# Two attention stages in one program block, no statistics of results, results sent out by sequence

**Profile.** One profiled execution on the slowest core, in us unless ns is written; L12 is line 12 of the kernel. 1 busy time (PEld: TensorE's weight loads), 2 busy tenths in 40 slices (PEclk: granted clock), 3 DMA queues, 4 the chain that ended last, 5 costly groups with the idle time before them and its releaser, 6 DMA issues. The chain is left out here.

```text
span 1196.9 us, 28144 instructions
## 1 busy us (share of the span) xinstructions
PE 1010.4 (84%) x9206; PEld 825.0 (69%) x9206; DVE 902.5 (75%) x2564; ACT 751.8 (63%) x2800; POOL 245.6 (21%) x467
## 2 busy tenths in 40 slices
PE   3999967578999975676999978999998995798885
PEld 3788854246777753555777758999997984576663
DVE  4888868886888868996777755666655886789994
ACT  2887887577788867886767754112212543688884
POOL 2233210002222212333222310000001122233331
PEclk8999998858999997888999998999998997899998
DMA  7330000000000000004222000000000100000002
GB/s 240 110 129 18 14 1 1 1 9 15 15 13 9 14 2 1 0 0 106 73 81 73 13 2 1 1 0 0 0 1 19 28 28 1 1 2 0 0 1 71
DMA packets 44428, 32.67 MB, mean 27 GB/s; under 512 B 16184, under 2 KB 43456, under 8 KB 44352
## 3 DMA queue, kind: packets, MB, share of 16 engines
q1 hardware_dynamic: 44352, 31.72, 8.9%
HBM read 23.32 MB, written 2.10 MB: 21 GB/s over the span
## 5 line engine op out<-in xcount | busy, mean ns | idle before, releaser
L807 ACT ACTIVATE L1a_pr<-L1a_scores,L1a_nm 128x128 f32<-128x128 f32 x256 | 93.1, 418 | 13.5 <-DVE L1a_nm L884 13.5
L807 ACT ACTIVATE L2a_pr<-L2a_scores,L2a_nm 128x128 f32<-128x128 f32 x256 | 90.8, 393 | 5.4 <-DVE L2a_nm L884 5.4
L807 ACT ACTIVATE L3f_pr<-L3f_scores,L3f_nm 128x128 f32<-128x128 f32 x256 | 90.0, 384 | 3.5 <-DVE L3f_nm L884 3.5
L807 ACT ACTIVATE L0a_pr<-L0a_scores,L0a_nm 128x128 f32<-128x128 f32 x256 | 90.8, 393 | 1.9 <-DVE L0a_nm L884 1.9
L807 ACT ACTIVATION_READ_ACCUMULATOR L1a_pr<-L1a_scores,L1a_nm 128x1 f32 x256 | 65.5, 256 | 0.0
L884 DVE TENSOR_REDUCE L2a_nm<-L2a_scores 128x4 f32<-128x512 f32 x64 | 42.2, 683 | 24.6 <-PE L2a_scores L654 24.6
L1825 PE MATMUL L2f_inner<-L2f_taT,L2f_loraBT 128*128 128x128 f32 x512 | 59.7, 275 | 0.9 <-DVE L2f_hs L1977 0.9
L1897 ACT COPY L2f_xTb<-L2f_xT 128x256 f32<-128x256 f32 x16 | 6.3, 408 | 84.5 <-PE L2f_inner L1814 84.5
L1814 PEld LDWEIGHTS L2f_inner<-L2f_xTb,L2f_wiT 128*128 128x128 f32 x512 | 58.3, 192 | 1.5 <-ACT L2f_loraBT L1781 1.1
L1814 PE MATMUL L2f_inner<-L2f_xTb,L2f_wiT 128*128 128x128 f32 x512 | 58.6, 275 | 0.9 <-ACT L2f_loraBT L1781 0.9
L807 ACT ACTIVATION_READ_ACCUMULATOR L2a_pr<-L2a_scores,L2a_nm 128x1 f32 x256 | 59.3, 232 | 0.0
(11 more groups left out here) (603 smaller groups left out, 3036.3 us busy)
## 6 DMA issues: line engine op xcount, KB each, us to landing
setup_ctx_nat<-in_ctx SPq DMA_DIRECT2D x4, 512.0 KB, 5.6
x_all<-in_x SPq DMA_DIRECT2D x1, 2048.0 KB, 12.5
L0a_ctxT<-ctxT_all SPq DMA_DIRECT2D x16, 128.0 KB, 2.0
L_ffn_w_w<-in_L_ffn_w SPq DMA_DIRECT2D x2, 1024.0 KB, 7.1
L1a_ctxT<-ctxT_all SPq DMA_DIRECT2D x16, 128.0 KB, 2.0
L2a_ctxT<-ctxT_all SPq DMA_DIRECT2D x16, 128.0 KB, 2.0
L3a_mem<-in_ctx SPq DMA_DIRECT2D x16, 128.0 KB, 2.0
out<-x_all SPq DMA_DIRECT2D x1, 2048.0 KB, 7.5
```

Of the source, the lines that this page charges most:

```text
L807: ex = act.activation(pr[q.s][:, j, h, :], S[j][:, h * P:h * P + P], ACT.Exp, bias=nm[q.s][:, j, h:h + 1], scale=-1.0, accum_out=ls[q.s][: ...
```

**Old kernel.**

| What | us |
|---|---|
| median of three runs | 1202.88 |
| the profiled execution's own time | 1198.72 |
| its span, first to last instruction | 1196.9 |
| TensorE matmul busy | 1010.4 (84%) |
| TensorE weight loads busy | 825.0 (69%) |
| VectorE busy | 902.5 (75%) |
| ScalarE busy | 751.8 (63%) |
| GpSimd busy | 245.6 (21%) |

**Task.**

```python
# layer 3, "xattn": one head, keys and values are [normed x, context], a sigmoid gate
normed = rmsnorm(h) * norm_w
pool   = concatenate([normed, memory], axis=1)
q, k   = normed @ q_w.T, pool @ k_w.T
attn   = softmax(where(causal_or_memory, q @ k.T / 16, -inf))
x      = x + (1 - alpha) * h + alpha * (attn @ pool)      # alpha = sigmoid(h @ gate_w.T + gate_b)

# layer 3, "ffn": an attention of 16 heads whose weights are mixed of 4 experts, by sequence
logits    = relu(mean(h, tokens) @ Wg1 + bg1) @ Wg2 + bg2  # one row of 4 for each sequence
two, idx  = top_k(logits, 2);  share = softmax(two)
Wq,bq,Wk,bk,Wv,bv = sum over the two chosen experts of share * its weights
x         = x + attention16(h, Wq, bq, Wk, bk, Wv, bv) @ Wo + bo
```

**Patch.** It has five parts.

- **One block.** `attention` can run inside another stage's open block. L3f's streams now follow L3a's directly on each engine; there is no meeting and no clearing of semaphores between them. L3f uses L3a's eight PSUM banks, and TensorE waits at its start until L3a's readers are done with all 16 sequences. The tiles of the stage before (`L2_ffn`) are allocated in a scope of their own that closes ahead of L3a.
- **Early gates one step sooner.** All of the early chain in L3a moves up by one step, in part to another bank. The normalisation of L3f's sequences 0 and 1 and VectorE's and ScalarE's mixing for sequence 0 are now issued within L3a's steps 14 to 16.
- **No statistics of results.** In L3f `add_out` ends with the write of x.
- **Results by sequence.** SP sends each sequence (128 KB) when its x is written; the last block is gone.
- **Late gates.** `pool_factors` on GpSimd moves from ahead of the fill to behind the spreading of sequence 0's keys, and `tensor_sums` and `vector_rows` from step -1 to step 0: on TensorE behind the scores of 0 and `turn_x` of 2, ahead of the keys of 1.

Further, the gates count on one semaphore for each engine in place of 17, with the same waits. The diff, cut:

```diff
 class Section:
     def block(self):
-        return self.nc.Block()
+        return self.nc.Block() if self.outer is None else nullcontext(self.outer.opened)
     def __exit__(self, *exc):
         self.ctx.__exit__(*exc)
-        if exc[0] is None and self.sems:
+        if self.outer is not None:
+            self.outer.sems += self.sems
+        elif exc[0] is None and self.sems:
...
 def attention(nc, g, name, kind, w, turned, needs, later=(), beside=None, after=None, out=None):
+    sec = Section(nc, name, after and after.sec)
+        if after:
+            ln, (S, T, F, G) = beside[2], after.banks
...
             @block.sync
+                if kind == MIXED:
+                    s_out = sec.sem("out")
+                    for b in range(NB):
+                        sp.wait_ge(s_x[b % 2], b // 2 + 1)
+                        sp.dma_start(out[b, :, :], g.x[:, b, :]).then_inc(s_out, 16)
+                    sp.wait_ge(s_out, 16 * NB)
...
             @block.gpsimd
-                if kind == MIXED:
-                    late.pool_factors(pool)
                         kb.then_inc(s_kbd[s], 1)
+                    if at_step(st, -1):
+                        late.pool_factors(pool)
...
             @block.tensor
                         piece(cur, scores)
                         piece(new, turn_x)
+                        if at_step(st, 0):
+                            late.tensor_sums(pe, T[0][:, 0:D])
                         piece(prev, turn_probs, 3)
                         piece(nxt, project_k, new, prev)
...
-                        if at_step(st, -1):
-                            late.tensor_sums(pe, T[0][:, 0:D])
-                if kind != MIXED:
+                if kind == MIXED:
+                    after.tensor(pe)
+                else:
                     fill()
...
             @block.vector
                     dve.tensor_tensor(g.x[:, q.b, :], Y, g.x[:, q.b, :], ALU.add).then_inc(s_x[s], 1)
+                    if kind == MIXED:
+                        return
                     dve.wait_ge(s_x[s], q.v)
                     apart(dve, g)
                     dve.bn_stats(g.stats[:, q.b, :], g.x[:, q.b, :])
...
+                        if kind == MIXED and isinstance(q.b, int) and q.b < 2:
+                            return
                         ln.vector_norm(dve, q.s, q.b)
...
                         if at_step(st, -2):
+                            dve.wait_ge(s_mixed[1][0], 1)
                             late.vector_seeds(dve)
...
                         piece(cur, least, 1)
+                        if at_step(st, 0):
+                            late.vector_rows(dve, T[0][:, 0:D])
                         piece(nxt, add_k)
...
-                    if at_step(st, -1):
-                        late.vector_rows(dve, T[0][:, 0:D])

 def gated_attention(nc, g, w, ctx_dram, gates, mixing, ln3, then):
...
             @block.scalar
+                    if n == 12:
+                        gates.scalar_share(act)
+                    if n == 14:
+                        act.wait_ge(gates.by_vector, gates.GATES)
+                        mixing.share(act, FixedStep(0, NB).at(0), 0)
+                    if n == 15:
+                        mixing.share(act, FixedStep(0, NB).at(0), 1)
...
             @block.vector
                     if has(0):
                         hide(n)
+                    if n == 13:
+                        gates.vector_shares(dve)
...
-                    if n == 9:
+                    if n == 8:
+                        dve.wait_ge(s_z, n + 2)
                         gates.vector_seeds(dve)
-                    if n == 13:
+                    if n == 12:
                         gates.vector_choice(dve)
-                    if n == 14:
-                        gates.vector_shares(dve)
+                    if n in (14, 15):
+                        ln3.vector_norm(dve, n - 14, n - 14)
+                    if n in (15, 16):
+                        mixing.more(dve, FixedStep(0, NB).at(0), n - 15)
...
+            class After:
+                banks = L + H, [ZG, ZQ], X[0], X[1]
+                @staticmethod
+                def tensor(pe):
+                    for s in (s_t, s_lg, s_pT, s_d1, s_z, s_q):
+                        pe.wait_ge(s, NB)
+            After.sec, sec.opened = sec, block
+            then(After)
-def finish(nc, g, out):
...
-                sp.dma_start(out.rearrange("b p d -> p b d"), g.x[:, :, :]).then_inc(s_out, 16)
-                sp.wait_ge(s_out, 16)
```

More of the change, by code:

```diff
@@ L9 @@
-from contextlib import ExitStack
+from contextlib import ExitStack, nullcontext
 import concourse.bass as bass
@@ L444, with attention @@
 COPIES = {PLAIN: "vvav", PRUNED: "aaaa", MASKED: "vvav", MIXED: "vvav"}
-def attention(nc, g, name, kind, w, turned, needs, later=(), beside=None):
-    sec = Section(nc, name)
+def attention(nc, g, name, kind, w, turned, needs, later=(), beside=None, after=None, out=None):
+    sec = Section(nc, name, after and after.sec)
     pruned = kind == PRUNED
@@ L501, in attention @@
         if kind == MIXED:
-            mixing, late = beside
+            mixing, late = beside[:2]
             mix, s_mixed = mixing.mix, mixing.s_mixed
@@ L541, in step @@
                         sp.dma_start(ctxT[new.s][:, :, :], g.ctxT[:, new.b, :, :]).then_inc(s_ctx[new.s], 16)
-                if kind != MIXED and not later:
+                if kind == MIXED:
[4 more added lines that the diff above has]
+                    sp.wait_ge(s_out, 16 * NB)
+                elif not later:
                     sweep(sp, step)
@@ L2047, in __init__ @@
         self.tk = TopTwo(at, "top", n, 1, E)
-        (self.s_set, self.s_aggr, self.s_r, self.s_spread, self.s_sum, self.s_rows, self.s_turned, self.s_pool,
-         self.s_hid_ps, self.s_hid, self.s_lg_ps, self.s_lg, self.s_top, self.s_e, self.s_st, self.s_g_ps,
-         self.s_gates) = (at.sem(k) for k in (
-             "set", "aggregated", "r", "factors_spread", "sums", "rows_kept", "rows_turned", "pooled", "hidden_ps",
-             "hidden", "logits_ps", "logits", "top", "exp", "steps", "gates_ps", "gates_made"))
+        self.s_set = at.sem("set")
+        self.by_vector, self.by_tensor, self.by_scalar, self.by_pool = (at.sem(f"by_{k}") for k in (
+            "vector", "tensor", "scalar", "pool"))
     def pool_set(self, pool):
@@ L2199, in more, with gated_attention @@
                                  ).then_inc(self.s_mixed[n][q.s], 1)
-def gated_attention(nc, g, w, ctx_dram, gates, mixing):
+def gated_attention(nc, g, w, ctx_dram, gates, mixing, ln3, then):
     sec = Section(nc, "L3a")
@@ L2619, in program @@
         f3["bg1"] = column("L3_ffn", "L3_ffn_bg1")
-        turned_attention(nc, g, "L2a", MASKED, w2, ["L2_xattn"], g.loads)
+        rest, g.loads = g.loads, []
+        scope.append(whole.enter_context(ExitStack()))
+        f2 = {k: matrix("L2_ffn", f"L2_ffn_{k}") for k in ("wi", "wo")}
+        f2["lora_A"] = load("L2_ffn", "L2_ffn_lora_A", [P, D], a["L2_ffn_lora_A"].rearrange("e r d -> (e r) d"))
+        f2["gate_w"] = load("L2_ffn", "L2_ffn_gate_w", [8, D], a["L2_ffn_gate_w"])
+        f2["lora_B"] = sb("L2_ffn_lora_B", [P, 8, P])[:, :, :]
+        for f in range(8):
+            loading("L2_ffn", f2["lora_B"][:, f, :].rearrange("p (e r) -> p e r", e=8),
+                    a["L2_ffn_lora_B"][:, f * P:f * P + P, :].rearrange("e p r -> p e r"))
+        f2["bi"] = column("L2_ffn", "L2_ffn_bi")
+        f2.update({k: row("L2_ffn", f"L2_ffn_{k}") for k in ("bo", "gate_b")})
+        turned_attention(nc, g, "L2a", MASKED, w2, ["L2_xattn"], g.loads + rest)
         lora_ffn(nc, g, f2)
+        scope.pop().close()
+        ln3 = LayerNorm(Place(nc, sb, "L3f"), g, (g.kept_mv, g.kept_rstd))
         gates = [ExpertGates(nc, sb, n, g, f3, lo, NB // 2) for n, lo in (("early_gates", 0), ("late_gates", NB // 2))]
         mixing = Mixing(nc, sb, g)
-        gated_attention(nc, g, a3, a["ctx_1024"], gates, mixing)
-        attention(nc, g, "L3f", MIXED, f3, None, ["L3_ffn"], (), (mixing, gates[1]))
-        finish(nc, g, out)
+        gated_attention(nc, g, a3, a["ctx_1024"], gates, mixing, ln3, lambda after: attention(
+            nc, g, "L3f", MIXED, f3, None, ["L3_ffn"], (), (mixing, gates[1], ln3), after, out))
 def turned_attention(nc, g, name, kind, w, needs, later=(), beside=None):
```

155 lines of the change are left out of this document (68 added, 87 removed).

**Predicted.** No engine alone was taken as the bound; L3f's step is a ring through three engines. Statistics 4.7, end 6.5 and boundary 5.9 sum to 17.1 us, taking the median from 1202.9 to 1185.8 us, range 1181 to 1191.

**After the run.** Run time went down by 1.4%.

The changed kernel took 1185.9 us, the median of four runs (1183.02 to 1188.5), where the kernel before took 1202.59 in the same session (1201.44 to 1204.09). The ratio is 0.986 with a 95% interval of 0.9832 to 0.9888, so it is faster by 13.5 to 20.2 us. The forecast was 1185.8.

A forecast was written before the change was run, and what follows sets the result against it.

The forecast's parts named there:

- Statistics: L3f's steps 3 to 12: without statistics the value add comes 0.47 us sooner per step, 4.7 us saved.
- The end: After the last write of x: the DMA issues sooner and only the last 128 KB count, 6.5 us saved.
- both of my bounds (2.0 and 3.5): Landing of a 128 KB store at the end: bounded by 2.0 and 3.5 us, taken as 2.4.
- L3a's tail: End of L3a: added normalisations and mixing move the last sequence's first combination from 1000.90 to 1002.6 us.
- The fill: Start of L3f: keys at the lower clock, scores of 0 at 1012.6 us, 7.0 us sooner.
- The late factors: GpSimd, behind the spreading of keys: delayed 1.2 us beside mixing, ending at 1014.6 us.
- The key add of 1: VectorE in step 0, behind sums and keys of 1: at 1018.0 us, 5.1 us sooner.
- From there step 0 is as before: Step 0 behind the key add of 1: unchanged, apart from 0.8 us for the clock rising sooner.
- the boundary: From L3a's end into L3f's step 0: 5.9 us saved, bounds 3.5 and 8.3.
- the fill keeps the upper clock: Rival, L3f's fill: less idle time keeps the clock up, 2.4 us more saved, 1183.4 us; chance 0.13.
- the factors hold step 0: Rival, step 0: GpSimd blocked through both mixing lots, boundary gives 3 us or less, 1188.7 us; chance 0.13.

The follow-up runs named there:

- e3: Kernel before with only two parts of the change, no statistics in L3f and results sent by sequence; blocks, order and gates as before: 1189.38 us.
- e1: Changed kernel with the statistics and their small write put back behind each write of x in L3f: 1189.01 us.
- the second profile: Another profiled execution of the unedited changed kernel, taken in the follow-up experiments: span 1181.4 us.
- e6: Changed kernel with one Newton round in place of three in the late gates' factors: 1181.79 us.
- e10: e7 with sixteen more unread transposes of the identity on TensorE ahead of the late gates' sums, three Newton rounds: 1181.72 us.
- e7: e5 with transposes of the identity, whose results nobody reads, in TensorE's gaps of fill and tail: 1182.31 us.
- e5: Changed kernel with TensorE's wait for the pooled gates in step 0 moved two pieces later, ahead of the second probability transposes: 1180.61 us.
- a1: Changed kernel run again without an edit: 1184.82 us.
- e2: Changed kernel with the results in one 2 MB DMA behind the last write of x, inside L3f's block, in place of 16: 1187.68 us.
- e4: Changed kernel with only the late gates' order put back, factors ahead of GpSimd's steps, sums and rows in step -1: 1184.78 us.

**Why the prediction came out right, step by step.**

The time was right to 0.1 us, and that closeness is luck: the kernel's four executions lie from 1183 to 1188.5, the profiled one was forecast at 1181.6 us and took 1183.02, and the steps missed by more, as the table of stretches shows. Where the points below give times from L3a's first normalisation (N), it is because the first profile is already 1.1 us ahead of the kernel before at N, and comparing times of the span would hide that much.

- **Statistics: 4.7 us forecast, 4.73 measured in e3_two_blocks (99.78 to 95.05), 4.45 in the changed kernel** (to 95.33). The mechanism is the forecast's: the value add moved up by 0.47 us until the value projection ends. Nine of the ten steps are 9.50 us; the last, from the scores of 13 to those of 14, is 9.79 in the changed kernel but 9.49 in e3, and 10.26 in e1 against 9.96 before. So the missing 0.3 us belongs to the joined kernel and not to the statistics. The place is ScalarE, which starts that step's first lot 0.85 us behind the start of the value add, where it is 0.56 in e3 and 0.57 in the steady steps of both. Why isn't shown, and the forecast put nothing there. The timelines of ScalarE in that step, of the changed kernel and of e3:

```profile
1146.91 1.15 ACT L2208 ACTIVATE mixing_mix<-experts,gates 128x1028 f32 x1 [0.88 <-DVE L3f_v L929]
```

```profile
1151.88 1.15 ACT L2198 ACTIVATE mixing_mix<-experts,gates 128x1028 f32 x1 [0.58 <-DVE L3f_v L924]
```

- **The end: 6.5 us forecast, 6.67 in the second profile, 5.99 in the first.** A store of 128 KB lands in 1.7 us, under both of my bounds (2.0 and 3.5) and under my 2.4. That it didn't show more has two causes: the first profile lost 0.73 us in its last projection, by the clock, a cost that I hadn't thought of, since before this projection was at full clock; and from issue to landing to the end there is 1.4 us behind the landing (3.56 - 0.45 - 1.7), where I had 0.9. The page "DMA: Bandwidth & Descriptors" of the Trainium skill (the section on the anatomy of one DMA) has a fixed part and a rate that give an estimate of 2.3 us for such a store. Its fit is for DMAs issued from GpSimd, and these are issued from SP; the measured 1.7 is less, and the measurement decides.
- **L3a's tail: 1.7 us later forecast, 1.77 and 1.52 measured.**
- **The fill: scores of 0 at 89.6 us from N forecast, 90.1 and 89.9 measured.** It kept the lower clock, as I had counted. The idle stretch is 1.69 us.
- **The late factors: end at 91.6 us from N forecast, 92.7 and 92.6 measured.** That the span's time came out as forecast (1014.56, 1014.6 forecast) is luck. The key add ended at 85.4 and 85.3, not 84.9, and the delay by VectorE's mixing is 1.75 us (0.99 on the keys' spreading, 0.76 on a tiny operation), not 1.2. The page "SBUF — State Buffer" of the Trainium skill (the section on the two sides of SBUF) has the loser blocked for the other's instruction. The trace agrees: the tiny operation started at 1010.32, beside the lot of 1010.21 to 1011.23, and ended at 1011.28. But an operation is held only for what is left of a lot, and a gap between the lots lets others pass at 0.20 us, so the whole of both lots, 2.3 us, was not reached. Nor did it hold step 0: e6 shows that.
- **The key add of 1 at 95.0 us from N forecast, 95.5 and 95.1 measured**: 4.6 and 5.0 us sooner, where 5.1 were forecast. The late factors were made up for behind them: the sums took 1.56 and 1.41 us, not 1.94, since the granted clock rose within them.
- **The step that failed: "From there step 0 is as before", with 0.8 us for a clock that rises sooner.** From the key add of 1 to the scores of 1 it took 8.53 us before (1031.60 - 1023.07); after, 9.47 in the first profile and 6.89 in the second, where 7.7 were forecast. I had one number for what has two outcomes. The clock was up by the keys of 1 in both, and then came TensorE's wait of 2.70 us for the pooled gates, which the change doesn't shorten (2.69 before); in it the clock fell in one and stayed in the other. So the boundary gave 3.7 us in one profile and 6.6 in the other, with 5.9 forecast. e10 against e7 shows that such a fall is brought by the idle wait itself, and e5 that the wait didn't have to be there. Of the rivals, "the fill keeps the upper clock" and "the factors hold step 0" are each false here, and both true in e7, where they cancel (256.7 us from L3a to the end, against 256.4 and 259.5).

What stays open is why the two executions part. Six profiles have the joined block with a wait of 2.7 us: step 0 kept the upper clock behind it in a1, e1 and e2, and lost it in the first one after, e4 and e6. The traces show that the two groups differ long before this wait. Read in windows of 1 us and counted from the start of L3a's last `d1`, the granted clock fell at L3a's end at 0.96 to 1.04 us in the three that lost it later and at 0.70 to 0.72 in the three that kept it, and rose again at 14.6 to 14.7 and at 14.4. The work ahead of the first fall lies alike (TensorE's last matmuls of L3a start 1.37 to 1.39 us ahead of that `d1` in all six), so the moment of the clock's changes against the work differs by 0.2 to 0.3 us, and what sets that moment isn't shown. Which share of the unprofiled runs has which wasn't measured, nor was the half of the boundary that is the missing meeting separated from the half that is L3f's work issued inside L3a.

The warmed kernels e7 and e10 and the moved wait of e5 are versions beyond the change. e5 (ratio 0.9835) is the one to keep: it costs nothing and adds no work. e10 has the shortest trace of the kernels that compute everything.

**What to carry to other kernels.**

- Price a wait on TensorE twice, as idle time and as the clock that can fall behind it, and give the second price as two cases and not as a mean: here 2.7 us of waiting cost nothing more in some executions and 2.7 us more in others. Put the wait where its first real reader stands; the pieces ahead of it are free cover.
- When a fill is made faster, ask at once which side chain was just in time. Here 2.8 us were won and lost on factors that had nothing to spare.
- An instruction taken off a ring of engines pays once per turn, up to the next arrival. Both numbers can be read before the change, from the start-to-start distance and from the end of the producer.

**What was not expected of the hardware.**

- Two executions of one kernel differ by 3.1 us already ahead of the changed stages (925.0 and 921.9 us to L3a's first normalisation). Profiles are better compared from a mark just ahead of the change.
- The fill kept the lower clock although its idle stretch shrank from 7.42 to 1.69 us; the mean granted clock from 1004 to 1020 us is 0.61 (0.57 in the second profile), where it was 0.50. With transposes that nobody reads in its gaps it is 1.00 from 1000 to 1010 us (e7). The page "TensorE: Matmul & The Clock Gate" of the Trainium skill (the section on the clock gate) has activity release the throttle, and e7 agrees.
- A store of 128 KB landed in 1.7 us and a load of the same size in 2.0.
